# A depthwise wavelet convolution: the channel loop written out, fewer zeros by another engine, and filter tables stored in another order

## The chip, the cores and the metric

The kernel runs on one core of a Trainium2 chip. The metric is the device time of one execution in microseconds; a profiled execution gives the rows below.

## The reference

The input x is 8 x 96 x 224 x 224 in float32. It is normalised in 32 groups of three channels, a depthwise three-level Haar wavelet convolution is applied, and x is added back.

```python
x = x + conv(group_norm(x, groups=32))
# conv, per channel:
cur = x
for i in range(3):                       # levels
    co = haar2d(cur)                     # 4 sub-bands at half the size
    cur = co[:, :, 0]
    coeffs.append(dwconv5x5(co, wconv_w[i]) * wscale[i])
next_ll = 0
for i in (2, 1, 0):
    coeffs[i][:, :, 0] += next_ll
    next_ll = ihaar2d(coeffs[i])
return dwconv5x5(x, base_w) * base_scale + base_b + next_ll
```

## The kernel before

One channel is one period of some 21 us: its 8 x 224 x 224 plane lies in one of six slots of X as 112 partitions by 3,584. ScalarE normalises a channel, TensorE transposes it into S, ScalarE and VectorE split it into a high and a low half in float16 (XH, XL), and TensorE convolves it with banded filters (TW0, TW1, TW2) into O and A. VectorE adds O to X (line 544), GpSimd adds the coarser levels N1 and N2, and SyncE loads and stores planes in four parts. The banded filters come from three tables in device memory, which the kernel builds first: VectorE copies the padded filters ZP into EA (table 0) or EB (tables 1 and 2, one after the other in slots 3 to 5 of X), and SyncE stores them. SyncE starts the first TW loads when all three tables are stored and all memsets are done. The channels run as turns of six: turn 0 and the last turn are written out, the 14 turns between them are a loop on each engine.

Of the kernel before, what the change touches and what calls it, by code (L numbers as in the profile page):

```python
# [11 lines left out]
def build(nc, x, base_w, base_b, base_scale, wconv_w, wscale, ident_c, avg_c, haar0_c, haar1_c, out):  # L12
# [6 lines left out]
    GC = 3  # L19
    R = 16  # L20
# [8 lines left out]
    TURNS = C // SLOTS  # L29
# [7 lines left out]
    EDGE = 2 * 48  # L37
    PXE = PX + 2 * EDGE

# [9 lines left out]
    with ctx:  # L49
# [60 lines left out]
        spread = [sem(f"spread{lv}") for lv in range(LV)]  # L110
        table_in = [sem(f"table_in{lv}") for lv in range(LV)]
# [34 lines left out]
        def at(per, i, k, const=0):  # L146

            return i * (per * SLOTS) + (per * k + const)

        def wait(eng, s, value):  # L150
            if not isinstance(value, int) or value > 0:
                eng.wait_ge(s, value)

        def first_of(i, k):
            return isinstance(i, int) and i * SLOTS + k <= 0

        def past_end(i, k):
            return isinstance(i, int) and i * SLOTS + k >= C

        def group_of(i, k):  # L160
            return i * 2 + (k // GC)
# [4 lines left out]
        def pair(k, v):  # L166
            return (UNITS * k + v) % 2
# [7 lines left out]
        def _(sp):  # L175
            def held(value):
                return value if isinstance(value, int) else sp.compute_val(value)

            def held_address(elements, size):
                place = held(elements)  # L180
                held(place * size)
                return place

            def wait_held(s, value):
                value = held(value)
                if not isinstance(value, int) or value > 0:
                    sp.wait_ge(s, value)

# [3 lines left out]
            def x_place(i, k):  # L192
                return held_address((i * SLOTS + k) * (H * W), 4)

            def load_part(i, k, q, place):
                s = k % SLOTS

                wait_held(stored[q], (i * SLOTS + k - SLOTS + 1) * 16)
                sp.dma_start(X[0:P, s, q * PART:(q + 1) * PART], plane(x, place, q)).then_inc(x_in[s], 16)  # L199

            def store_part(i, k, q, place):
                s = k % SLOTS
                wait_held(xadd_done, at(PARTS, i, k, q + 1))
                sp.dma_start(plane(out, place, q), X[0:P, s, q * PART:(q + 1) * PART]).then_inc(stored[q], 16)

            def load_tw(i, k):
                b = k % 2
                place = [held_address((i * SLOTS + k) * (32 * n), 2) for n in (PX, PXE)]


                wait_held(o_done, at(UNITS, i, k, -UNITS))
# [10 lines left out]
                wait_held(l2_done, at(1, i, k, -1))  # L222
                for half in range(2):
                    half_tile(TW2, 2, half, 0)
                wait_held(l1_done, at(1, i, k, -1))
# [14 lines left out]
            for k in range(GC):  # L240
                for q in range(PARTS):
                    load_part(0, k, q, x_place(0, k))
# [10 lines left out]
            for k in range(GC, SLOTS):  # L253
                for q in range(PARTS):
                    load_part(0, k, q, x_place(0, k))


            def turn(i):
                for k in range(SLOTS):
                    if not past_end(i, k + 1):  # L260
                        load_tw(i, k + 1)
                    store = not first_of(i, k)
                    load = store and not past_end(i, k + 5)
                    out_place = x_place(i, k - 1) if store else 0
                    in_place = x_place(i, k + 5) if load else 0
                    for q in range(PARTS + 1):
                        if store and q < PARTS:
                            store_part(i, k - 1, q, out_place)
                        if load and q > 0:
                            load_part(i, k + 5, q - 1, in_place)  # L270

            turn(0)
            with sp.Fori(1, TURNS - 1) as i:
                turn(i)
            turn(TURNS - 1)
            for q in range(PARTS):
                store_part(TURNS, -1, q, x_place(TURNS, -1))
# [4 lines left out]
        def _(pool):  # L282
            nc.gpsimd.memset(X[0:C, 3:6, :], 0.0).then_inc(edges_clear, 1)
            for t in (TW0, TW1, TW2):
                nc.gpsimd.memset(t[:, :, :], 0.0).then_inc(pads_clear, 1)
            for t in (XH, XL):
                nc.gpsimd.memset(t[:, :, :, :], 0.0).then_inc(pads_clear, 1)
            for t in (XH1, XL1, XH2, XL2):
                nc.gpsimd.memset(t[:, :, :], 0.0).then_inc(pads_clear, 1)

            def n1_add(i, k):
                wait(pool, n1_evac, at(1, i, k, 1))
# [6 lines left out]
            def x_add(i, k):  # L299
                wait(pool, n1_ready, at(1, i, k, 1))  # L300
                wait(pool, fin, at(UNITS, i, k, UNITS))
                for q in range(PARTS):
                    v = X[0:P, k % SLOTS, q * PART:(q + 1) * PART].rearrange(
# [8 lines left out]
            def turn(i):  # L312
                for k in range(SLOTS):
                    if not first_of(i, k):
                        n1_add(i, k - 1)
                        x_add(i, k - 1)

            turn(0)
            with pool.Fori(1, TURNS - 1) as i:
                turn(i)  # L320
            turn(TURNS - 1)
            n1_add(TURNS, -1)
            x_add(TURNS, -1)

        @block.scalar
        def _(act):
            nc.scalar.memzero(ZP[:, :, :, :, :]).then_inc(pads_clear, 1)

            def high_t(i, k, g):
                wait(act, t_full, at(NG, i, k, g + 1))  # L330
                src = s_bank(g)[:, 0:4 * P].rearrange("p (j m) -> p j m", m=P)
                nc.scalar.activation(XH[:, k % 2, 4 * g:4 * g + 4, SHIFT:SHIFT + P], src, ACT.Copy).then_inc(t_high, 1)  # L332

            def high_1(i, k, h):
                n = 4 if h == 0 else NG - 4
                wait(act, h1_full, at(2, i, k, h + 1))
# [3 lines left out]
            def high_2(i, k):  # L340
                wait(act, h2_full, at(1, i, k, 1))
                src = S[0][:, 0:2 * P].rearrange("p (j m) -> p j m", m=P)
                nc.scalar.activation(XH2[:, :, SHIFT:SHIFT + P], src, ACT.Copy).then_inc(h2_high, 1)  # L343
# [5 lines left out]
            def normalise(i, k, n):  # L349
                wait(act, gn_ready, group_of(i, k) + 1)  # L350

                wait(act, t_full, at(NG, i, k - 1, NORM_GROUPS[n]))
                j0, j1 = NORM[n]
                src = X[0:P, k % SLOTS, :].rearrange("p (r j c) -> p j r c", r=R, c=16)[:, j0:j1, :, :]
# [3 lines left out]
            def n2_out(i, k):  # L358
                wait(act, l2_done, at(1, i, k, 1))
                wait(act, n1_ready, at(1, i, k))  # L360
                dst = N2[0:P, :].rearrange("p (r w) -> p r w", r=4)
                for b in range(2):
                    op = nc.scalar.activation(dst[:, :, 28 * b:28 * b + 28], bank_view(A[b], 4, 28)[0:P], ACT.Identity,  # L363
                                              scale=0.25 / (S_X * S_W), bias=bias[0:P, bass.ds(i * SLOTS + k, 1)])
                op.then_inc(n2_evac, 1)

            def n1_out(i, k):
                wait(act, l1_done, at(1, i, k, 1))
                wait(act, xadd_done, at(PARTS, i, k))
# [13 lines left out]
            for n in range(3):  # L383
                normalise(0, 0, n)
            act.wait_ge(pads_clear, 10)
            for g in range(NG):
                high_t(0, 0, g)

            def turn(i):
                for k in range(SLOTS):  # L390
                    more = not past_end(i, k + 1)
                    if not first_of(i, k):
                        n1_out(i, k - 1)
                    if more:
                        normalise(i, k + 1, 0)
                    for h in range(2):
                        high_1(i, k, h)
                    if more:
                        normalise(i, k + 1, 1)
                        for g in (0, 1):  # L400
                            high_t(i, k + 1, g)
                    high_2(i, k)
                    if more:
                        normalise(i, k + 1, 2)
                        for g in (2, 3):
                            high_t(i, k + 1, g)
                    n2_out(i, k)
                    if more:
                        for g in (4, 5, 6):
# [477 lines left out]
```

## Time and profile before

| what | before |
| --- | --- |
| median of 3 runs | 2127.27 us (2124.82 to 2127.78) |
| the profiled execution's own time | 2123.19 us |
| its span | 2121.4 us |
| TensorE busy | 1842.7 us, 87% |
| VectorE busy | 1512.7 us, 71% |
| ScalarE, GpSimd busy | 46%, 47% |
| DMA | 366.59 MB, 173 GB/s |
| instructions | 99805 |

Shares are of the span and average over the start, the loop and the end. "Issue" is time in which an engine waited for nothing that the profile shows. A wait for several semaphores is put down to the one that came last.

### The profile page before, as it was taken

The numbers are of one execution on the slowest core, as the hardware profiler recorded it, in microseconds if no ns is written. First come the engines' busy times: TensorE is split into PE (matmuls) and PEld (weight loads), VectorE is DVE, ScalarE is ACT, GpSimd is POOL, SyncE is SP. The second block draws the span as 40 slices with busy tenths as digits, with TensorE's granted clock in tenths as the row PEclk, the third lists the DMA queues.
The fourth block names the chain that finished last, engine by engine and source line by source line (L and its number), as shares of the span: only waits on it lengthen the run. The fifth ranks groups of instructions, "written<-read, shape, count | busy, mean of one in ns | idle before, by whom it ended". The sixth has DMA issues, their size and how long they took to land.

```text
span 2121.4 us, 99805 instructions
## 1 busy us (share of the span) xinstructions
PE 1842.7 (87%) x41696; PEld 1675.0 (79%) x41696; DVE 1512.7 (71%) x3294; ACT 967.1 (46%) x1669; POOL 993.9 (47%) x974
## 2 busy tenths in 40 slices
PE   0289998989989899897989989899898989989996
PEld 0178887878878788787878878788787878878886
DVE  9387876767767678676777767678676868767763
ACT  1244454545545445454545545444454545545542
POOL 5034553535444445353535444445353535545445
PEclk9999999999999999999999999999999999999998
DMA  6556666665656566565665656566565666666643
GB/s 178 173 153 192 186 179 175 180 190 159 190 157 187 153 190 180 165 176 161 182 188 156 195 152 186 159 190 179 170 188 161 188 175 173 180 174 178 189 124 100
DMA packets 148219, 366.59 MB, mean 173 GB/s; under 512 B 24608, under 2 KB 61472, under 8 KB 147488
## 3 DMA queue, kind: packets, MB, share of 16 engines
q1 hardware_dynamic: 147776, 360.00, 59.5%
q8 instruction: 361, 5.91, 1.2%
q14 instruction: 82, 0.67, 0.1%
HBM read 194.56 MB, written 165.35 MB: 170 GB/s over the span
## 4 chain that ended last, share of the span: by engine, by line
PE 49%; issue 15%; DVE 13%; DMA 11%; POOL 6%; ACT 3%; SPq 3%; ACTq 0%; DVEq 0%; POOLq 0%
PE O L650 27%; PE A L650 10%; PE S L643 9%; DMA out<-X 7%; POOL X L309 4%; DVE X L544 3%; DVE ST L480 3%; DMA X<-in_x 2%; DMA table<-X 2%; DVE XL L521 2%; POOL N L296 2%; DVE XL L528 1%; ACT XH L338 1%; ACT N L371 1%; SPq L199 1%
## 5 line engine op out<-in xcount | busy, mean ns | idle before, releaser
L650 PE MATMUL O<-TW,XH 64*128 64x96 f16 (+3 forms) x16128 | 1084.5, 218 | 74.7 <-issue 56.9
L650 PEld LDWEIGHTS O<-TW,XH 64*128 64x128 f16 (+1 forms) x16128 | 790.7, 96 | 159.3 <-issue 123.6
L650 PE MATMUL O<-TW,XL 64*128 64x96 f16 (+3 forms) x8064 | 839.8, 218 | 47.5 <-issue 47.5
L309 POOL TENSOR_TENSOR X<-X,N 112x448 f32<-112x448 f32 x768 | 769.6, 1043 | 14.3 <-POOL N L296 13.4
L296 POOL TENSOR_TENSOR N<-N 112x448 f32<-112x448 f32 x192 | 194.9, 1036 | 1108.3 <-ACT N L371 1108.3
L650 PEld LDWEIGHTS O<-TW,XL 64*128 64x128 f16 (+1 forms) x8064 | 527.5, 96 | 51.0 <-issue 50.7
L544 DVE SCALAR_TENSOR_TENSOR X<-O,X 112x448 f32<-112x448 f32 (+2 forms) x960 | 509.2, 572 | 43.3 <-PE O L650 39.2
L332 ACT ACTIVATE XH<-S 128x448 f16<-128x448 f32 x672 | 335.0, 543 | 364.1 <-PE S L643 289.7
L480 DVE BATCH_NORM_STATS2 ST<-X 112x6 f32<-112x448 f32 x768 | 438.1, 614 | 33.4 <-DMA X<-in_x 33.1
L521 DVE TENSOR_TENSOR XL<-S,XH 128x448 f16<-128x448 f32 x672 | 393.8, 618 | 76.1 <-ACT XH L332 67.8
L643 PE MATMUL S<-ident,XN 112*128 112x112 f32 x2688 | 341.3, 265 | 78.9 <-DVE XL L528 58.3
L650 PE MATMUL A<-TW,XH 64*128 64x80 f16 (+5 forms) x8256 | 405.7, 201 | 1.3 <-issue 1.3
L356 ACT ACTIVATE XN<-X,NB,RG 112x1024 f32<-112x1024 f32 (+1 forms) x288 | 398.6, 1385 | 2.0 <-DVE SQ L516 1.3
L528 DVE TENSOR_TENSOR XL<-S,XH 128x448 f16<-128x448 f32 x192 | 99.7, 561 | 394.0 <-ACT XH L338 394.0
L650 PE MATMUL A<-TW,XL 64*128 64x96 f16 (+6 forms) x4128 | 375.7, 201 | 0.0
L643 PEld LDWEIGHTS S<-ident,XN 112*128 112x128 f32 x2688 | 270.7, 142 | 109.1 <-DVE XL L528 59.9
L650 PEld LDWEIGHTS A<-TW,XH 64*128 64x128 f16 (+1 forms) x8256 | 348.8, 98 | 1.0 <-issue 0.9
L650 PEld LDWEIGHTS A<-TW,XL 64*128 64x128 f16 (+1 forms) x4128 | 253.6, 97 | 0.7 <-issue 0.7
L371 ACT ACTIVATE N<-A 112x448 f32<-112x448 f32 x192 | 93.9, 541 | 239.6 <-PE A L650 239.6
L363 ACT ACTIVATE N<-A,bias 112x112 f32<-112x112 f32 x192 | 57.6, 351 | 316.0 <-PE A L650 316.0
L338 ACT ACTIVATE XH<-S 128x448 f16<-128x448 f32 x192 | 84.7, 498 | 18.5 <-PE S L663 18.5
L343 ACT ACTIVATE XH<-S 128x224 f16<-128x224 f32 x96 | 34.3, 358 | 121.5 <-PE S L676 121.5
(56 smaller groups left out, 505.3 us busy)
## 6 DMA issues: line engine op xcount, KB each, us to landing
X<-in_x SPq DMA_DIRECT2D x384, 392.0 KB
out<-X SPq DMA_DIRECT2D x384, 392.0 KB
TW<-table SPq DMA_DIRECT2D x384, 72.0 KB
TW<-table SPq DMA_DIRECT2D x384, 30.0 KB
table<-X SPq DMA_DIRECT2D x2, 4032.0 KB, 20.1
table<-EA SPq DMA_DIRECT2D x1, 2880.0 KB, 15.6
XN<-in_wconv_w SPq DMA_DIRECT2D x1, 112.5 KB, 2.2
ident<-in_ident SPq DMA_DIRECT2D x1, 49.0 KB, 1.8
```

The source lines that it names most:

```text
L296: op = nc.gpsimd.tensor_tensor(v[:, :, a, :, :], v[:, :, a, :, :], n, ALU.add)
L309: op = nc.gpsimd.tensor_tensor(v[:, :, a, :, :], v[:, :, a, :, :], n, ALU.add)
L332: nc.scalar.activation(XH[:, k % 2, 4 * g:4 * g + 4, SHIFT:SHIFT + P], src, ACT.Copy).then_inc(t_high, 1)
L338: nc.scalar.activation(XH1[:, 4 * h:4 * h + n, SHIFT:SHIFT + P], src, ACT.Copy).then_inc(h1_high, 1)
L356: nc.scalar.activation(dst, src, ACT.Identity, scale=RG[0:P, 0:1], bias=NB[0:P, 0:1]).then_inc(norm_done, 1)
L371: op = nc.scalar.activation(N1[0:P, b * 4 * HC:(b + 1) * 4 * HC], A[b][0:P, 0:4 * HC], ACT.Copy, scale=0.5 / (S_X * S_W))
L480: op = nc.vector.bn_stats(ST[0:P, 8 * (k % GC) + c, :], X[0:P, k % SLOTS, c * PIECE:(c + 1) * PIECE])
L521: return nc.vector.tensor_tensor(XL[:, k % 2, 4 * g:4 * g + 4, SHIFT:SHIFT + P], src, XH[:, k % 2, 4 * g:4 * g + 4, SHIFT:SHIFT + P], ALU. ...
L528: nc.vector.tensor_tensor(XL1[:, 4 * h:4 * h + n, SHIFT:SHIFT + P], src, XH1[:, 4 * h:4 * h + n, SHIFT:SHIFT + P], ALU.subtract).then_inc( ...
L544: op = nc.vector.scalar_tensor_tensor(t, bank_view(O[pair(k, v)][b], 8, e1 - e0)[0:P], 1.0 / (S_X * S_W), t, ALU.mult, ALU.add)
L643: op = nc.tensor.transpose(bank[:, n * P:(n + 1) * P], XN[0:P, at_n:at_n + 128], ident[:, :])
L650: op = nc.tensor.matmul(bank, lhs, rhs, start=not begun[0], stop=True, skip_group_check=True)
```

## The change

The loop over turns goes on every engine: each of the 96 channels is written out, and all wait values, addresses and the bias column are constants. GpSimd's ten memsets go; ScalarE zeroes ZP, the two edges of each entry of EB, TW0 to TW2, only the margins of XH and XL, and XH1 to XL2. Tables are built and stored in the order 1, 0, 2, and of each the first 16 channels are one transfer and the other 80 a second one. The first TW loads wait for the first transfers alone; the input of channels 3 to 5 still waits for all. VectorE takes the statistics of channels 3 and 4 after channel 0 instead of before it and inside it.

```diff
@@ sync
-            sp.wait_ge(spread[0], 1)
-            sp.dma_start(table[0].ap(), EA[:, :]).then_inc(table_in[0], 16)
-            sp.wait_ge(spread[1], 1)
-            sp.dma_start(table[1].ap(), EB).then_inc(table_in[1], 16)
-            sp.wait_ge(spread[2], 1)
-            sp.dma_start(table[2].ap(), EB).then_inc(table_in[2], 16)
+            for lv, tile in ((1, EB), (0, EA), (2, EB)):
+                sp.wait_ge(spread[lv], 1)
+                for c0, c1, s in ((0, FIRST, table_first), (FIRST, C, table_in)):
+                    sp.dma_start(table[lv].ap()[c0:c1, :], tile[c0:c1, :]).then_inc(s[lv], 16)
+            sp.wait_ge(pads_clear, 12)
+            for lv in range(LV):
+                sp.wait_ge(table_first[lv], 16)
+            load_tw(0)
             for lv in range(LV):
                 sp.wait_ge(table_in[lv], 16)
-            sp.wait_ge(pads_clear, 9)
-            load_tw(0, 0)
...
-            turn(0)
-            with sp.Fori(1, TURNS - 1) as i:
-                turn(i)
-            turn(TURNS - 1)
+            for ch in range(C):
...
@@ gpsimd
-            nc.gpsimd.memset(X[0:C, 3:6, :], 0.0).then_inc(edges_clear, 1)
-            for t in (TW0, TW1, TW2):
-                nc.gpsimd.memset(t[:, :, :], 0.0).then_inc(pads_clear, 1)
-            for t in (XH, XL):
-                nc.gpsimd.memset(t[:, :, :, :], 0.0).then_inc(pads_clear, 1)
-            for t in (XH1, XL1, XH2, XL2):
-                nc.gpsimd.memset(t[:, :, :], 0.0).then_inc(pads_clear, 1)
@@ scalar
             nc.scalar.memzero(ZP[:, :, :, :, :]).then_inc(pads_clear, 1)
+            edges = EB.rearrange("c (e n) -> c e n", n=PXE)
+            for e0 in (0, EDGE + PX):
+                nc.scalar.memzero(edges[:, :, e0:e0 + EDGE]).then_inc(edges_clear, 1)
+            for t in (TW0, TW1, TW2):
+                nc.scalar.memzero(t[:, :, :]).then_inc(pads_clear, 1)
+            for t in (XH, XL):
+                for m0, m1 in ((0, SHIFT), (SHIFT + P, MCOL)):
+                    nc.scalar.memzero(t[:, :, :, m0:m1].rearrange("p b n m -> p (b n) m")).then_inc(pads_clear, 1)
+            for t in (XH1, XL1, XH2, XL2):
+                nc.scalar.memzero(t[:, :, :]).then_inc(pads_clear, 1)
@@ vector
-            dve.wait_ge(pads_clear, 10)
+            dve.wait_ge(pads_clear, 1)
...
+            dve.wait_ge(edges_clear, 2)
+            spread_table(1, EB)
             spread_table(0, EA)
-            dve.wait_ge(edges_clear, 1)
-            spread_table(1, EB)
...
+            dve.wait_ge(table_first[1], 16)
             dve.wait_ge(table_in[1], 16)
             spread_table(2, EB)
...
-            chan_stats(0, 3, 0, 8)
...
+                if ch == 0:
+                    chan_stats(3, 0, 8)
+                    chan_stats(4, 0, 8)
```

## Rows read from the trace of the kernel before

**Rows 1.** TensorE's waits, 225 to 1990 us: line, releaser, total us, times, longest us

```profile
PE O L650 <- issue: 103.6, 38, 5.2
```

**Rows 2.** TensorE's waits, 130 to 230 us, in the written-out first turn

```profile
PE A L650 <- issue: 0.6, 1, 0.6
PE O L650 <- issue: 0.3, 1, 0.3
```

**Rows 3.** The timeline of the start: start us, us, engine, line, what, idle before

```profile
6.06 24.09 DVE L445 TENSOR_SCALAR XN<-XN 96x75 f32<-96x75 f32 x16
...
29.49 0.43 POOL L289 MEMSET XL<- 128x288 f16 x1
...
68.31 6.29 DVE L474 COPY X<-ZP 96x480 f16<-96x480 f16 x32 [5.24 <-DMA table<-X]
...
92.63 1.72 SPq L214 DMA_DIRECT2D TW<-table  x4
...
98.59 0.31 PE L650 MATMUL O<-TW,XH 64*128 64x80 f16 x4 [17.07 <-DMA TW<-table]
```

More of the change, by code:

```diff
@@ L37, in build @@
     EDGE = 2 * 48
+    FIRST = 16
     PXE = PX + 2 * EDGE
@@ L110, in build @@
         spread = [sem(f"spread{lv}") for lv in range(LV)]
+        table_first = [sem(f"table_first{lv}") for lv in range(LV)]
         table_in = [sem(f"table_in{lv}") for lv in range(LV)]
@@ L144, in build, with at, past_end, group_of @@
         block = ctx.enter_context(nc.Block())
-        def at(per, i, k, const=0):
-            return i * (per * SLOTS) + (per * k + const)
+        def at(per, ch, const=0):
+            return per * ch + const
         def wait(eng, s, value):
-            if not isinstance(value, int) or value > 0:
+            if value > 0:
                 eng.wait_ge(s, value)
[L154 to L161, printed above, removed]
+        def past_end(ch):
+            return ch >= C
+        def group_of(ch):
+            return ch // GC
         def bank_view(bank, rows, cols):
             return bank[:, 0:rows * cols].rearrange("p (r w) -> p r w", r=rows)
-        def pair(k, v):
-            return (UNITS * k + v) % 2
+        def pair(ch, v):
+            return (UNITS * ch + v) % 2
         S_OF = {"h1a": 0, "h1b": 1, "t0": 0, "t1": 1, "h2": 0, "t2": 1, "t3": 0, "t4": 1, "t5": 0, "t6": 1}
@@ L175, in _, with x_place, load_part, store_part @@
         def _(sp):
[L176 to L187, printed above, removed]
             def plane(t, place, q):
                 return bass.AP(t.tensor, place + q * PART, [[FREE, RB], [C * H * W, B], [1, PART]])
[L192 to L198, printed above, removed]
+            def x_place(ch):
+                return ch * (H * W)
+            def load_part(ch, q, place):
+                s = ch % SLOTS
+                wait(sp, stored[q], (ch - SLOTS + 1) * 16)
                 sp.dma_start(X[0:P, s, q * PART:(q + 1) * PART], plane(x, place, q)).then_inc(x_in[s], 16)
-            def store_part(i, k, q, place):
-                s = k % SLOTS
-                wait_held(xadd_done, at(PARTS, i, k, q + 1))
+            def store_part(ch, q, place):
+                s = ch % SLOTS
+                wait(sp, xadd_done, at(PARTS, ch, q + 1))
                 sp.dma_start(plane(out, place, q), X[0:P, s, q * PART:(q + 1) * PART]).then_inc(stored[q], 16)
[L206 to L211, printed above, removed]
+            def load_tw(ch):
+                b = ch % 2
+                place = [ch * (32 * n) for n in (PX, PXE)]
+                wait(sp, o_done, at(UNITS, ch, -UNITS))
                 for r2 in range(4):
@@ L220, in half_tile @@
                     sp.dma_start(tile[64 * half:64 * half + 64, b, row * 48:row * 48 + n], src).then_inc(tw_in[b], 16)
-                wait_held(l2_done, at(1, i, k, -1))
+                wait(sp, l2_done, at(1, ch, -1))
                 for half in range(2):
                     half_tile(TW2, 2, half, 0)
-                wait_held(l1_done, at(1, i, k, -1))
+                wait(sp, l1_done, at(1, ch, -1))
                 for half in range(2):
@@ L239, in _ @@
             sp.dma_start(bias[:, :], base_b.partition_broadcast(128)).then_inc(consts_in, 16)
-            for k in range(GC):
+            for ch in range(GC):
                 for q in range(PARTS):
-                    load_part(0, k, q, x_place(0, k))
-            sp.wait_ge(spread[0], 1)
-            sp.dma_start(table[0].ap(), EA[:, :]).then_inc(table_in[0], 16)
-            sp.wait_ge(spread[1], 1)
-            sp.dma_start(table[1].ap(), EB).then_inc(table_in[1], 16)
-            sp.wait_ge(spread[2], 1)
@@ L249, in _ @@
+            load_tw(0)
             for lv in range(LV):
                 sp.wait_ge(table_in[lv], 16)
-            sp.wait_ge(pads_clear, 9)
-            load_tw(0, 0)
-            for k in range(GC, SLOTS):
+            for ch in range(GC, SLOTS):
                 for q in range(PARTS):
[L255 to L270, printed above, removed]
@@ L272, in _ @@
-            turn(0)
-            with sp.Fori(1, TURNS - 1) as i:
-                turn(i)
-            turn(TURNS - 1)
+                    load_part(ch, q, x_place(ch))
+            for ch in range(C):
+                if not past_end(ch + 1):
+                    load_tw(ch + 1)
+                store = ch > 0
+                load = store and not past_end(ch + 5)
+                out_place = x_place(ch - 1) if store else 0
+                in_place = x_place(ch + 5) if load else 0
+                for q in range(PARTS + 1):
+                    if store and q < PARTS:
+                        store_part(ch - 1, q, out_place)
+                    if load and q > 0:
+                        load_part(ch + 5, q - 1, in_place)
@@ L282, in _, with n1_add @@
         def _(pool):
[L283 to L292 removed]
+            def n1_add(ch):
+                wait(pool, n1_evac, at(1, ch, 1))
                 v = N1[0:P, :].rearrange("p (r two c d) -> p r two c d", two=2, c=QC, d=2)
@@ L297, in n1_add, with x_add @@
                 op.then_inc(n1_ready, 1)
-            def x_add(i, k):
-                wait(pool, n1_ready, at(1, i, k, 1))
-                wait(pool, fin, at(UNITS, i, k, UNITS))
+            def x_add(ch):
+                wait(pool, n1_ready, at(1, ch, 1))
+                wait(pool, fin, at(UNITS, ch, UNITS))
                 for q in range(PARTS):
-                    v = X[0:P, k % SLOTS, q * PART:(q + 1) * PART].rearrange(
+                    v = X[0:P, ch % SLOTS, q * PART:(q + 1) * PART].rearrange(
                         "p (r two c d) -> p r two c d", two=2, c=HC, d=2)
@@ L310, in x_add @@
                     op.then_inc(xadd_done, 1)
[L312 to L323, printed above, removed]
+            for ch in range(C):
+                if ch > 0:
+                    n1_add(ch - 1)
+                    x_add(ch - 1)
+            n1_add(C - 1)
+            x_add(C - 1)
         @block.scalar
@@ L347, in _, with normalise, n2_out @@
             NORM_GROUPS = (2, 4, NG)
-            def normalise(i, k, n):
-                wait(act, gn_ready, group_of(i, k) + 1)
-                wait(act, t_full, at(NG, i, k - 1, NORM_GROUPS[n]))
+            def normalise(ch, n):
+                wait(act, gn_ready, group_of(ch) + 1)
+                wait(act, t_full, at(NG, ch - 1, NORM_GROUPS[n]))
                 j0, j1 = NORM[n]
-                src = X[0:P, k % SLOTS, :].rearrange("p (r j c) -> p j r c", r=R, c=16)[:, j0:j1, :, :]
+                src = X[0:P, ch % SLOTS, :].rearrange("p (r j c) -> p j r c", r=R, c=16)[:, j0:j1, :, :]
                 dst = XN[0:P, j0 * 256:j1 * 256].rearrange("p (j r c) -> p j r c", r=R, c=16)
                 nc.scalar.activation(dst, src, ACT.Identity, scale=RG[0:P, 0:1], bias=NB[0:P, 0:1]).then_inc(norm_done, 1)
-            def n2_out(i, k):
-                wait(act, l2_done, at(1, i, k, 1))
-                wait(act, n1_ready, at(1, i, k))
+            def n2_out(ch):
+                wait(act, l2_done, at(1, ch, 1))
+                wait(act, n1_ready, at(1, ch))
                 dst = N2[0:P, :].rearrange("p (r w) -> p r w", r=4)
@@ L363, in n2_out, with n1_out @@
                     op = nc.scalar.activation(dst[:, :, 28 * b:28 * b + 28], bank_view(A[b], 4, 28)[0:P], ACT.Identity,
-                                              scale=0.25 / (S_X * S_W), bias=bias[0:P, bass.ds(i * SLOTS + k, 1)])
+                                              scale=0.25 / (S_X * S_W), bias=bias[0:P, ch:ch + 1])
                 op.then_inc(n2_evac, 1)
-            def n1_out(i, k):
-                wait(act, l1_done, at(1, i, k, 1))
-                wait(act, xadd_done, at(PARTS, i, k))
+            def n1_out(ch):
+                wait(act, l1_done, at(1, ch, 1))
+                wait(act, xadd_done, at(PARTS, ch))
                 for b in range(2):
@@ L383, in _ @@
             for n in range(3):
-                normalise(0, 0, n)
-            act.wait_ge(pads_clear, 10)
+                normalise(0, n)
+            act.wait_ge(pads_clear, 12)
             for g in range(NG):
[L387 to L409, printed above, removed]
-                            high_t(i, k + 1, g)
-                    if k % GC == 1 and not past_end(i, k + 2):
-                        root(group_of(i, k) + 1)
-            turn(0)
-            with act.Fori(1, TURNS - 1) as i:
-                turn(i)
-            turn(TURNS - 1)
-            n1_out(TURNS, -1)
+                high_t(0, g)
+            for ch in range(C):
+                more = not past_end(ch + 1)
+                if ch > 0:
+                    n1_out(ch - 1)
+                if more:
+                    normalise(ch + 1, 0)
+                for h in range(2):
+                    high_1(ch, h)
+                if more:
+                    normalise(ch + 1, 1)
+                    for g in (0, 1):
+                        high_t(ch + 1, g)
+                high_2(ch)
+                if more:
+                    normalise(ch + 1, 2)
+                    for g in (2, 3):
+                        high_t(ch + 1, g)
+                n2_out(ch)
+                if more:
+                    for g in (4, 5, 6):
+                        high_t(ch + 1, g)
+                if ch % GC == 1 and not past_end(ch + 2):
+                    root(group_of(ch) + 1)
+            n1_out(C - 1)
         @block.vector
@@ L511, in stats_scale @@
                 step(nc.vector.tensor_scalar(SQ[0:P, 5:6], SQ[0:P, 5:6], -0.5 * S_X, 1.5 * S_X, ALU.mult, ALU.add), group, 7)
-                wait(dve, norm_done, at(3, i, k))
+                wait(dve, norm_done, at(3, ch))
                 step(nc.vector.tensor_tensor(RG[0:P, :], SQ[0:P, 4:5], SQ[0:P, 5:6], ALU.mult), group, 8)
@@ L516, in stats_scale, with low_t, low_1 @@
                 nc.vector.memset(SQ[0:P, 6:7], 0.0).then_inc(gn_ready, 1)
-            def low_t(i, k, g):
-                wait(dve, t_high, at(NG, i, k, g + 1))
+            def low_t(ch, g):
+                wait(dve, t_high, at(NG, ch, g + 1))
                 src = s_bank(g)[:, 0:4 * P].rearrange("p (j m) -> p j m", m=P)
-                return nc.vector.tensor_tensor(XL[:, k % 2, 4 * g:4 * g + 4, SHIFT:SHIFT + P], src,
-                                               XH[:, k % 2, 4 * g:4 * g + 4, SHIFT:SHIFT + P], ALU.subtract)
-            def low_1(i, k, h):
+                return nc.vector.tensor_tensor(XL[:, ch % 2, 4 * g:4 * g + 4, SHIFT:SHIFT + P], src,
+                                               XH[:, ch % 2, 4 * g:4 * g + 4, SHIFT:SHIFT + P], ALU.subtract)
+            def low_1(ch, h):
                 n = 4 if h == 0 else NG - 4
-                wait(dve, h1_high, at(2, i, k, h + 1))
+                wait(dve, h1_high, at(2, ch, h + 1))
                 src = S[h][:, 0:n * P].rearrange("p (j m) -> p j m", m=P)
@@ L529, in low_1, with low_2 @@
                                         XH1[:, 4 * h:4 * h + n, SHIFT:SHIFT + P], ALU.subtract).then_inc(h1_low, 1)
-            def low_2(i, k):
-                wait(dve, h2_high, at(1, i, k, 1))
+            def low_2(ch):
+                wait(dve, h2_high, at(1, ch, 1))
                 src = S[0][:, 0:2 * P].rearrange("p (j m) -> p j m", m=P)
@@ L535, in low_2, with final @@
                                         ALU.subtract).then_inc(h2_low, 1)
-            def final(i, k, v):
-                wait(dve, o_done, at(UNITS, i, k, v + 1))
-                wait(dve, fin, at(UNITS, i, k, v))
+            def final(ch, v):
+                wait(dve, o_done, at(UNITS, ch, v + 1))
+                wait(dve, fin, at(UNITS, ch, v))
                 e0, e1 = REACH[v]
                 for b in range(2):
-                    t = X[0:P, k % SLOTS, b * 8 * W:(b + 1) * 8 * W].rearrange("p (r w) -> p r w", r=8)[:, :, e0:e1]
-                    op = nc.vector.scalar_tensor_tensor(t, bank_view(O[pair(k, v)][b], 8, e1 - e0)[0:P],
+                    t = X[0:P, ch % SLOTS, b * 8 * W:(b + 1) * 8 * W].rearrange("p (r w) -> p r w", r=8)[:, :, e0:e1]
+                    op = nc.vector.scalar_tensor_tensor(t, bank_view(O[pair(ch, v)][b], 8, e1 - e0)[0:P],
                                                         1.0 / (S_X * S_W), t, ALU.mult, ALU.add)
                 op.then_inc(fin, 1)
+            dve.wait_ge(edges_clear, 2)
+            spread_table(1, EB)
             spread_table(0, EA)
-            dve.wait_ge(edges_clear, 1)
-            spread_table(1, EB)
-            for k in range(GC):
-                op = chan_stats(0, k, 0, 8)
+            for ch in range(GC):
+                op = chan_stats(ch, 0, 8)
             stats_mean(op, 0)
@@ L561, in _ @@
             for g in range(NG):
-                low_t(0, 0, g).then_inc(t_low, 1)
-            chan_stats(0, 3, 0, 8)
-            def turn(i):
-                for k in range(SLOTS):
-                    more = not past_end(i, k + 1)
-                    stats = not past_end(i, k + 4)
-                    fresh = k % GC == 1 and not past_end(i, k + 2)
-                    for h in range(2):
-                        low_1(i, k, h)
-                    final(i, k, 0)
-                    if more:
-                        for g in (0, 1):
-                            low_t(i, k + 1, g).then_inc(t_low, 1)
-                    if stats:
-                        chan_stats(i, k + 4, 0, 2)
-                    low_2(i, k)
-                    if stats:
-                        chan_stats(i, k + 4, 2, 3)
-                    final(i, k, 1)
-                    if stats:
-                        chan_stats(i, k + 4, 3, 5)
-                    final(i, k, 2)
-                    if more:
-                        for g in (2, 3):
-                            low_t(i, k + 1, g).then_inc(t_low, 1)
-                    if stats:
-                        last = chan_stats(i, k + 4, 5, 8)
-                    if fresh:
-                        stats_mean(last, group_of(i, k) + 1)
-                    final(i, k, 3)
-                    final(i, k, 4)
-                    if more:
-                        op = low_t(i, k + 1, 4)
-                        if fresh:
-                            op = take_mean(group_of(i, k) + 1)
-                            op.then_inc(t_low, 1)
-                            wait(dve, t_low, at(NG, i, k + 1, 5))
-                            op = nc.vector.memset(SQ[0:P, 7:8], 0.0)
-                            stats_var(op, group_of(i, k) + 1)
-                        else:
-                            op.then_inc(t_low, 1)
-                        low_t(i, k + 1, 5).then_inc(t_low, 1)
-                        op = low_t(i, k + 1, 6)
-                        if fresh:
-                            take_var(group_of(i, k) + 1).then_inc(var_ready, 1)
-                            op = nc.vector.memset(SQ[0:P, 7:8], 0.0)
-                        op.then_inc(t_low, 1)
-                        if fresh:
-                            stats_scale(i, k + 2, group_of(i, k) + 1)
@@ L613, in _ @@
-            turn(0)
-            with dve.Fori(1, TURNS - 1) as i:
-                turn(i)
-            turn(TURNS - 1)
+                low_t(0, g).then_inc(t_low, 1)
+            for ch in range(C):
+                more = not past_end(ch + 1)
+                stats = ch > 0 and not past_end(ch + 4)
+                fresh = ch % GC == 1 and not past_end(ch + 2)
+                for h in range(2):
+                    low_1(ch, h)
+                final(ch, 0)
+                if more:
+                    for g in (0, 1):
+                        low_t(ch + 1, g).then_inc(t_low, 1)
+                if stats:
+                    chan_stats(ch + 4, 0, 2)
+                low_2(ch)
+                if stats:
+                    chan_stats(ch + 4, 2, 3)
+                final(ch, 1)
+                if stats:
+                    chan_stats(ch + 4, 3, 5)
+                final(ch, 2)
+                if more:
+                    for g in (2, 3):
+                        low_t(ch + 1, g).then_inc(t_low, 1)
+                if stats:
+                    last = chan_stats(ch + 4, 5, 8)
+                if fresh:
+                    stats_mean(last, group_of(ch) + 1)
+                final(ch, 3)
+                final(ch, 4)
+                if more:
+                    op = low_t(ch + 1, 4)
+                    if fresh:
+                        op = take_mean(group_of(ch) + 1)
+                        op.then_inc(t_low, 1)
+                        wait(dve, t_low, at(NG, ch + 1, 5))
+                        op = nc.vector.memset(SQ[0:P, 7:8], 0.0)
+                        stats_var(op, group_of(ch) + 1)
+                    else:
+                        op.then_inc(t_low, 1)
+                    low_t(ch + 1, 5).then_inc(t_low, 1)
+                    op = low_t(ch + 1, 6)
+                    if fresh:
+                        take_var(group_of(ch) + 1).then_inc(var_ready, 1)
+                        op = nc.vector.memset(SQ[0:P, 7:8], 0.0)
+                    op.then_inc(t_low, 1)
+                    if fresh:
+                        stats_scale(ch + 2, group_of(ch) + 1)
+                if ch == 0:
+                    chan_stats(3, 0, 8)
+                    chan_stats(4, 0, 8)
@@ L623, in average, with free_for_t, transposes @@
                 return nc.tensor.matmul(S[1][0:P, place:place + 1], avg[:, :], src, start=True, stop=True)
-            def free_for_t(i, k, g):
+            def free_for_t(ch, g):
                 if g < 2:
-                    return h1_low, at(2, i, k - 1, g + 1)
+                    return h1_low, at(2, ch - 1, g + 1)
                 if g == 2:
-                    return t_low, at(NG, i, k, 2)
+                    return t_low, at(NG, ch, 2)
                 if g == 3:
-                    return h2_low, at(1, i, k - 1, 1)
-                return t_low, at(NG, i, k, g - 1)
-            def transposes(i, k, g, averaged=None):
-                wait(pe, norm_done, at(3, i, k, (1, 1, 2, 2, 3, 3, 3)[g]))
-                s, value = free_for_t(i, k, g)
+                    return h2_low, at(1, ch - 1, 1)
+                return t_low, at(NG, ch, g - 1)
+            def transposes(ch, g, averaged=None):
+                wait(pe, norm_done, at(3, ch, (1, 1, 2, 2, 3, 3, 3)[g]))
+                s, value = free_for_t(ch, g)
                 wait(pe, s, value)
@@ L652, in add, with haar_1 @@
                 return op
-            def haar_1(i, k):
-                wait(pe, t_low, at(NG, i, k, NG))
+            def haar_1(ch):
+                wait(pe, t_low, at(NG, ch, NG))
                 for h in range(2):
@@ L665, in haar_1, with haar_2 @@
                     op.then_inc(h1_full, 1)
-            def haar_2(i, k):
-                wait(pe, h1_low, at(2, i, k, 2))
-                if not past_end(i, k + 1):
-                    wait(pe, t_low, at(NG, i, k + 1, 1))
+            def haar_2(ch):
+                wait(pe, h1_low, at(2, ch, 2))
+                if not past_end(ch + 1):
+                    wait(pe, t_low, at(NG, ch + 1, 1))
                 for part, t in enumerate((XH1, XL1)):
@@ L681, in _, with weights @@
             TOP, BOTTOM, ALL = slice(0, 64), slice(64, 128), slice(0, 128)
-            def weights(tile, k, rows, r0, r1, part, c0, c1):
-                return tile[rows, k % 2, :].rearrange("p (r a c) -> p r a c", a=2, c=24)[:, r0:r1, part, c0:c1]
+            def weights(tile, ch, rows, r0, r1, part, c0, c1):
+                return tile[rows, ch % 2, :].rearrange("p (r a c) -> p r a c", a=2, c=24)[:, r0:r1, part, c0:c1]
             def columns(v):
@@ L763, in level_2 @@
                         yield add(bank_view(A[bank], 4, 28)[:, :, a0 - 28 * bank:a1 - 28 * bank], lhs,
-                                  weights(TW2, k, rows, 4 * row, 4 * row + 4, wp, a0 - c0 + 4, a1 - c0 + 4), begun[bank])
+                                  weights(TW2, ch, rows, 4 * row, 4 * row + 4, wp, a0 - c0 + 4, a1 - c0 + 4), begun[bank])
             def side_by_side(one, other):
@@ L769, in side_by_side, with period @@
                 return pair
-            def period(i, k):
-                more = not past_end(i, k + 1)
-                fresh = k % GC == 1 and not past_end(i, k + 2)
+            def period(ch):
+                more = not past_end(ch + 1)
+                fresh = ch % GC == 1 and not past_end(ch + 2)
                 begun = [[[False], [False]] for _ in range(UNITS)]
-                pe.wait_ge(tw_in[k % 2], (i * 3 + (k // 2) + 1) * (16 * TWN))
-                if first_of(i, k):
+                pe.wait_ge(tw_in[ch % 2], (ch // 2 + 1) * (16 * TWN))
+                if ch == 0:
@@ L803, in period @@
[L803 to L812 removed]
+                wait(pe, fin, at(UNITS, ch, -1))
@@ new lines, in period @@
+                outer(ch, 0, begun[0])
+                if ch > 0:
+                    outer_1(ch - 1)
+                inner(ch, 0, begun[0])
+                haar_1(ch)
+                own(ch, 0, begun[0]).then_inc(o_done, 1)
+                if more:
+                    transposes(ch + 1, 0)
+                    transposes(ch + 1, 1)
+                wait(pe, fin, at(UNITS, ch, 0))
+                own(ch, 1, begun[1])
+                haar_2(ch)
+                outer(ch, 1, begun[1])
+                wait(pe, fin, at(UNITS, ch, 1))
@@ new lines, in period @@
+                outer(ch, 2, begun[2])
+                inner(ch, 1, begun[1]).then_inc(o_done, 1)
+                inner(ch, 2, begun[2])
+                own(ch, 2, begun[2]).then_inc(o_done, 1)
+                if more:
+                    transposes(ch + 1, 2)
+                    transposes(ch + 1, 3)
+                wait(pe, fin, at(UNITS, ch, 2))
+                own(ch, 3, begun[3])
+                outer(ch, 3, begun[3])
+                begun2 = [[False], [False]]
+                wait(pe, h2_low, at(1, ch, 1))
@@ L813, in period @@
+                wait(pe, n1_evac, at(1, ch))
+                side_by_side(level_2(ch, 0, TOP, 0, 0, begun2), level_2(ch, 0, BOTTOM, 1, 32, begun2))
+                inner(ch, 3, begun[3]).then_inc(o_done, 1)
+                wait(pe, fin, at(UNITS, ch, 3))
+                outer(ch, 4, begun[4])
+                top, bottom = side_by_side(level_2(ch, 1, TOP, 0, 16, begun2), level_2(ch, 1, BOTTOM, 1, 48, begun2))
                 top.then_inc(top_done, 1)
                 bottom.then_inc(bottom_done, 1)
-                inner(i, k, 4, begun[4])
@@ L816, in period @@
-                wait(pe, bottom_done, at(6, i, k, 6))
-                for op in level_2(i, k, 1, TOP, 1, 16, begun2):
+                inner(ch, 4, begun[4])
+                wait(pe, bottom_done, at(6, ch, 6))
+                for op in level_2(ch, 1, TOP, 1, 16, begun2):
                     pass
                 op.then_inc(l2_done, 1)
-                own(i, k, 4, begun[4]).then_inc(o_done, 1)
+                own(ch, 4, begun[4]).then_inc(o_done, 1)
                 if more:
-                    transposes(i, k + 1, 4, group_of(i, k) + 1 if fresh else None)
-                    transposes(i, k + 1, 5)
+                    transposes(ch + 1, 4, group_of(ch) + 1 if fresh else None)
+                    transposes(ch + 1, 5)
@@ L824, in period @@
                 begun1 = [[False], [False]]
-                wait(pe, n2_evac, at(1, i, k, 1))
-                own_1(i, k, range(4), begun1)
+                wait(pe, n2_evac, at(1, ch, 1))
+                own_1(ch, range(4), begun1)
                 if more:
-                    transposes(i, k + 1, 6, group_of(i, k) + 1 if fresh else None)
-                own_1(i, k, range(4, NG), begun1)
+                    transposes(ch + 1, 6, group_of(ch) + 1 if fresh else None)
+                own_1(ch, range(4, NG), begun1)
@@ L835, in _ @@
             for g in range(NG):
-                transposes(0, 0, g)
-            def turn(i):
-                for k in range(SLOTS):
-                    period(i, k)
-            turn(0)
-            with pe.Fori(1, TURNS - 1) as i:
-                turn(i)
-            turn(TURNS - 1)
-            outer_1(TURNS, -1)
+                transposes(0, g)
+            for ch in range(C):
+                period(ch)
+            outer_1(C - 1)
 def kernel(x, L0_conv_base_w, L0_conv_base_b, L0_conv_base_scale, L0_conv_wconv_w, L0_conv_wscale):
```

106 lines of the change are left out of this document (38 added, 68 removed).

## The prediction

> In the steady state TensorE sets the pace. A channel takes about 21 us, and in the looped channels TensorE waits 103.6 us for nothing that the profile shows ("issue"), in 38 waits [rows 1]. The first six channels are the same code without the loop, and a stretch of 100 us there has two such waits, 0.9 us together [rows 2]. The 38 waits therefore belong to the loop's 13 back edges, about 8 us each. Written out, the kernel has no back edge. The instructions that do the work stay the same, so I count about 100 us as removed, nearly all on the critical path, because VectorE and ScalarE have room to follow.
>
> The start is a second, separate gain. The first convolution matmul comes at 98.6 us, after a wait for the tables [rows 3]. VectorE's sixteen small multiplies on line 445 end at 30.2 us, together with GpSimd's last memset at 29.9 us [rows 3]. I read that as the memsets holding VectorE up; on ScalarE the zeros should free about 20 us. The spread of table 2 waits until 68.3 us for table 1 to be stored from the same buffer, and 18 us more pass from its end to the first load of TW [rows 3]. With table 1 first and 16 channels moved ahead, I expect the spread of table 2 to start near 48 us and the first matmul near 66 us, 32 us sooner. The later half of this is partly lost: channel 1's TW and the inputs of channels 3 to 5 queue behind the rest of the tables, and VectorE's statistics of channels 3 and 4 now stand together. I keep 30 us of it.
>
> Sum: 2127 - 102 - 32 + 2 is about 1995 us.
>
> The strongest way to the other side: the engines cannot take in straight code as fast as the loop, and every one of 96 channels gets a wait like the longest one of 5.2 us [rows 1], which adds 500 us and takes back 100, so that the time is about 2490 us. The straight first channels speak against it.
>
> I predict 1995 us, between 1968 and 2020. Chance of faster by over 0.2%: 0.95; within 0.2%: 0.02; slower by over 0.2%: 0.03.

## The result and the profile after

| kernel | median | ratio to before, 95% interval |
| --- | --- | --- |
| before | 2126.05 us | |
| changed | 2004.24 us (2000.89 to 2008.23) | 0.9428 [0.9405, 0.9451] |

The profiled execution took 2006.58 us, its span was 2004.8 us; before, the span was 2121.4 us. To divide the 116.6 us between the two spans, take one event that both traces have in every channel, ScalarE's pair of N1 outputs, and read the first and the last of it. First the kernel before, from its timeline (start us, us, engine, line, what, idle before):

```profile
129.79 0.98 ACT L371 ACTIVATE N<-A 112x448 f32<-112x448 f32 x2 [1.51 <-PE A L650]
...
2105.89 0.98 ACT L371 ACTIVATE N<-A 112x448 f32<-112x448 f32 x2 [3.08 <-PE A L650]
```

Then the same of the changed kernel:

```profile
105.30 0.98 ACT L352 ACTIVATE N<-A 112x448 f32<-112x448 f32 x2 [5.08 <-PE A L624]
...
1989.32 0.98 ACT L352 ACTIVATE N<-A 112x448 f32<-112x448 f32 x2 [3.08 <-PE A L624]
```

The start brings the first one 24.5 us forward. From the first to the last it takes 1884.0 us instead of 1976.1 us, 92.1 us less. What follows the last one takes 15.5 us in both.

For the first of these stretches, the changed kernel's answer to [rows 1], TensorE's waits from 225 to 1990 us (total us, times, longest us):

```profile
PE S L617 <- DVE XL L504: 55.4, 80, 0.7
PE A L624 <- issue: 11.7, 21, 1.2
PE O L624 <- issue: 11.5, 20, 1.4
...
PE S L617 <- issue: 2.3, 2, 1.6
PE S L597 <- issue: 1.3, 1, 1.3
...
PE S L637 <- issue: 0.4, 1, 0.4
```

The issue waits fall from 103.6 us to 27.2 us, and none is over 1.6 us. So the straight code has small waits of its own. The wait for VectorE's low halves, 44.5 us before in the same stretch, is 11 us longer.

Of the 38 issue waits before, 26 are long and come in pairs, 125 to 130 us apart: one pair at each of the 13 back edges, the jumps from the end of the loop to its beginning. The pairs last 6.1 to 9.0 us and add up to 96.9 us. One back edge in the kernel before, in its table by stretches (stretch, us, busy us and count of each engine, granted clock, DMA share, GB/s):

```profile
320.00:344.90 24.90, 23.62 (x524) 21.62 (x518) 20.30 (x51) 12.33 (x23) 10.06 (x10) 1.00 0.67 195
344.90:352.00 7.10, 0.79 (x18) 0.56 (x19) 0.54 (x1) 0.00 (x0) 0.00 (x0) 0.78 0.69 192
352.00:356.00 4.00, 4.00 (x85) 3.03 (x82) 0.00 (x0) 1.93 (x3) 0.88 (x1) 0.54 0.35 84
356.00:360.00 4.00, 4.00 (x52) 3.59 (x50) 3.36 (x7) 2.94 (x6) 3.84 (x5) 1.00 0.08 23
```

and in its timeline there:

```profile
348.97 0.32 PE L650 MATMUL O<-TW,XH 64*128 64x80 f16 x4 [4.04 <-issue]
...
351.85 0.26 PE L650 MATMUL O<-TW,XL 64*128 64x96 f16 x1 [2.27 <-issue]
```

TensorE stands for 4.04 and 2.27 us, and the first 4 us after that run at a granted clock of 0.54, close to the lower level of 1.2 GHz, before it is 1.00 again. About 0.46 x 4 = 1.8 us are lost to that; the same 4 us behind the other twelve back edges stand at 0.50 to 0.60, which makes some 24 us in all, and TensorE's busy time fell by 23.6 us (1842.7 to 1819.1 us) for the same 41696 matmuls. Together: 76.4 us of issue waits and 23.6 us of busy time go, 10.9 us of waits for VectorE come, which makes about 89 of the 92 us; the two stretches of 225 to 1990 us do not hold the same channels, so this is an estimate.

The start, in the changed kernel's timeline, answers to [rows 3], whose first TW row goes on, in the kernel before, with

```profile
94.39 2.54 SPq L220 DMA_DIRECT2D TW<-table  x4
```

The changed kernel:

```profile
6.05 1.89 DVE L421 TENSOR_SCALAR XN<-XN 96x75 f32<-96x75 f32 x16
...
45.38 6.28 DVE L450 COPY X<-ZP 96x480 f16<-96x480 f16 x32 [4.54 <-DMA table<-X]
...
60.77 8.12 SPq L199 DMA_DIRECT2D TW<-table  x4
68.94 4.99 SPq L205 DMA_DIRECT2D TW<-table  x4
...
76.33 0.32 PE L624 MATMUL O<-TW,XH 64*128 64x80 f16 x4 [17.74 <-DMA TW<-table]
...
102.79 0.31 PE L624 MATMUL O<-TW,XH 64*128 64x80 f16 x4 [2.43 <-DMA TW<-table]
```

The 16 multiplies take 1.89 us instead of 24.09 us, and the spread of table 2 starts 22.9 us sooner. The first TW load is issued 31.9 us sooner, but the eight TW loads now take 13.1 us to issue (8.12 and 4.99 us) instead of 4.3 us (1.72 and 2.54 us), so that the first convolution matmul is only 22.3 us sooner. The matmul at 102.79 us begins channel 1 and waits 2.43 us for its TW.

### The profile page after: what moved, and what is told of

The parts are those of the page before. It is cut to its first block, busy times and chain, and to the rows that moved or that the text cites. A ratio compares the mean times of both kernels' runs of the same rounds, so it can differ in the third digit from the quotient of the medians.

```text
span 2004.8 us, 93435 instructions
## 1 busy us (share of the span) xinstructions
PE 1819.1 (91%) x41696; PEld 1656.3 (83%) x41696; DVE 1492.1 (74%) x3294; ACT 978.1 (49%) x1682; POOL 963.7 (48%) x964
## 4 chain that ended last, share of the span: by engine, by line
issue 52%; POOL 48%; POOLq 0%
POOL X L283 38%; POOL N L270 10%; POOLq L153 0%; POOLq L49 0%; POOLq L270 0%; POOLq L850 0%
## 5 line engine op out<-in xcount | busy, mean ns | idle before, releaser
L624 PE MATMUL O<-TW,XH 64*128 64x96 f16 (+3 forms) x16128 | 1072.3, 217 | 30.4 <-DMA TW<-table 20.2
L624 PEld LDWEIGHTS O<-TW,XH 64*128 64x128 f16 (+1 forms) x16128 | 782.1, 95 | 111.8 <-issue 71.9
L624 PE MATMUL O<-TW,XL 64*128 64x96 f16 (+3 forms) x8064 | 826.6, 216 | 3.9 <-issue 3.9
L624 PEld LDWEIGHTS O<-TW,XL 64*128 64x128 f16 (+1 forms) x8064 | 517.6, 96 | 5.8 <-issue 5.6
L624 PE MATMUL A<-TW,XH 64*128 64x80 f16 (+5 forms) x8256 | 399.9, 198 | 7.8 <-issue 7.6
L624 PE MATMUL A<-TW,XL 64*128 64x96 f16 (+6 forms) x4128 | 368.7, 198 | 5.8 <-issue 5.4
L624 PEld LDWEIGHTS A<-TW,XH 64*128 64x128 f16 (+1 forms) x8256 | 340.6, 96 | 8.5 <-issue 8.3
L624 PEld LDWEIGHTS A<-TW,XL 64*128 64x128 f16 (+1 forms) x4128 | 244.4, 96 | 8.9 <-issue 8.9
```

The costliest lines, as they stand in the source:

```text
L624: op = nc.tensor.matmul(bank, lhs, rhs, start=not begun[0], stop=True, skip_group_check=True)
```

## The experiments

The theory: the loop's back edges on TensorE are the main cause, about four fifths of the gain, and GpSimd's memsets holding up VectorE most of the rest. Rivals: back edges or computed waits of other engines; the shared semaphore instead of the memsets themselves; the 16 channels moved ahead.

**All loops written out, start as before.** On each of the five engines:

```diff
-            with pe.Fori(1, TURNS - 1) as i:
+            for i in range(1, TURNS - 1):
                 turn(i)
```

> The kernel before with its 14 looped turns written out on all five engines, and nothing else: the start (zeros, table order, statistics) is as before. Theory A, the 13 back edges cost TensorE about 7 us net each: the stretch from the first to the last N1 output of ScalarE falls from 1976 us by about 92 us, the start stays at 98.6 us, and the time is about 2034 us (2025 to 2045). Rival B, the back edges are hidden and the gain comes from the start: 2120 to 2128 us.

Measured: 2027.71 us, ratio 0.9521 [0.9498, 0.9545], about 102 us less. In its trace the stretch from the first to the last N1 output shrinks by 93 us. TensorE's waits in it, 225 to 1990 us:

```profile
PE S L643 <- DVE XL L528: 56.1, 81, 0.7
PE O L650 <- issue: 12.5, 20, 1.5
PE A L650 <- issue: 9.7, 15, 1.0
```

The loop is the main cause: rival B falls. Medians and traces differ by some 9 us, since one profiled run stands on each side: that of the kernel before lies 6 us under its median here, that of this kernel 3 us above.

**TensorE's loop alone written out.** The edit above for `pe` only; the other four keep their loops and computed waits.

> The kernel before with the loop written out on TensorE alone; the other four engines keep their loops and computed wait values. Theory A1, the gap is TensorE's own: nearly all of the 92 us is there, about 2034 us (2028 to 2050), and TensorE's issue waits between 225 and 1990 us fall from 103.6 us to under 35 us. Rival A2, TensorE stands because other engines go round their loops or compute their waits: the time stays above 2090 us, and TensorE has a wait of 3 us or more on another engine every 126 us.

Measured: 2042.68 us, ratio 0.9615 [0.9578, 0.9653], about 82 us less. Its waits of TensorE, 225 to 1990 us:

```profile
PE S L643 <- DVE XL L528: 62.7, 78, 2.0
PE O L650 <- issue: 13.4, 22, 1.5
PE A L650 <- issue: 9.0, 14, 1.5
PE S L643 <- DVE GM L495: 7.0, 10, 0.8
```

The long issue waits are gone with TensorE's loop alone, so they are its own, and A2 falls. The edit takes away TensorE's back edges and its own computed waits at once; that the long waits stood at the back edges alone speaks for the former. The other engines' loops account for the rest, 20 us by the ratios and 11 us by the traces, where the stretch from the first to the last N1 output shrinks by 82 us here and by 93 us with all loops written out; the two waits for VectorE are then 10.3 us longer (62.7 and 7.0 us against 56.1 and 3.3 us).

**The new start alone, all loops kept.** The changes of the sync, gpsimd, scalar and vector parts of the diff up to channel 0, with the loops as before.

> The kernel before with the new start alone (zeros on ScalarE, tables 1, 0, 2 with the first 16 channels ahead, statistics of channels 3 and 4 after channel 0); all loops stay. Theory: the two parts add, so the start gives the 24.5 us by which channel 0's N1 output moved, and the time is about 2101.5 us (2096 to 2107). Rival: the start is worth more or less with loops behind it, because the looped kernel has gaps in which a late start is made up: 2115 us or more.

Measured: 2108.56 us, ratio 0.9903 [0.9876, 0.9929], about 21 us less. The wait of TensorE in the loop, 225 to 1990 us, is what it was:

```profile
PE O L658 <- issue: 103.0, 39, 5.2
```

The two parts add: 0.9521 x 0.9903 = 0.9429, and the whole change measured 0.9428. The time is a little above the forecast span of 2096 to 2107 us; the runs of before beside it spread over 10 us (2124.09 to 2133.74 us). In its trace the first N1 output comes 23.4 us sooner, but the stretch from there to the last one is 7.8 us longer than before. So that a part of the start's gain is lost again behind it, as the rival has it, is not ruled out, though its 2115 us were not reached.

**The changed kernel with the memsets back on GpSimd,** VectorE waiting for ZP and the edges alone, and ScalarE zeroing only ZP:

```diff
+            nc.gpsimd.memset(X[0:C, 3:6, :], 0.0).then_inc(edges_clear, 1)
+            for t in (TW0, TW1, TW2):
+                nc.gpsimd.memset(t[:, :, :], 0.0).then_inc(pads_clear, 1)
...
-            nc.scalar.memzero(ZP[:, :, :, :, :]).then_inc(pads_clear, 1)
+            nc.scalar.memzero(ZP[:, :, :, :, :]).then_inc(zp_clear, 1)
...
-            dve.wait_ge(pads_clear, 1)
+            dve.wait_ge(zp_clear, 1)
```

> The changed kernel with the ten memsets back on GpSimd (full tiles, as before) and a semaphore of its own for ZP, so that VectorE waits for ScalarE's zeros of ZP and for the edges but not for GpSimd's other memsets. Theory: a GpSimd memset holds up VectorE's multiplies themselves; the 16 multiplies that took 1.9 us take 20 us or more again, the first convolution matmul comes some 15 to 20 us later, and the time is about 2020 us (2014 to 2026). Rival: only the wait on the shared semaphore cost time, so the multiplies stay near 2 to 4 us and the time is within 4 us of the changed kernel's 2004 us.

Measured: 2024.15 us, ratio 0.9507 [0.9485, 0.9529], 20 us above the changed kernel by the medians, 17 us by the ratios. From its timeline:

```profile
6.08 24.06 DVE L420 TENSOR_SCALAR XN<-XN 96x75 f32<-96x75 f32 x16
...
29.48 0.43 POOL L272 MEMSET XL<- 128x288 f16 x1
...
94.61 0.32 PE L623 MATMUL O<-TW,XH 64*128 64x80 f16 x4 [16.26 <-DMA TW<-table]
```

The multiplies take 24.06 us again although VectorE waits for none of those memsets before them, and the first convolution matmul comes 18.3 us later. The memsets themselves hold VectorE up; the semaphore does not explain it. In the kernel before, the wait for all memsets stands right behind these multiplies, and the last memset ended at 29.9 us, so the wait alone would have held VectorE nearly as long; both had to go.

**The changed kernel with each table in one transfer,** order 1, 0, 2 kept:

```diff
-                for c0, c1, s in ((0, FIRST, table_first), (FIRST, C, table_in)):
-                    sp.dma_start(table[lv].ap()[c0:c1, :], tile[c0:c1, :]).then_inc(s[lv], 16)
+                sp.dma_start(table[lv].ap(), tile[:, :]).then_inc(table_in[lv], 16)
```

> The changed kernel with each table stored in one transfer, in the same order 1, 0, 2; the first TW loads wait for all three whole tables. Theory: moving 16 channels ahead gives back what it wins, because the first TW loads then share the DMA engines with the other 80 channels (the four TW0 loads took 8.1 us to issue instead of 1.7 us); without it the first TW load is issued near 74 us instead of 60.8 us, the first convolution matmul comes at 78 to 82 us instead of 76.3 us, and the time is 2002 to 2011 us. Rival: the first part ahead is worth the 9 us by which the TW loads were issued sooner, or more: 2013 us or above, and the first matmul after 85 us.

Measured: 2004.79 us, ratio 0.9434 [0.9399, 0.9470]; the changed kernel has 0.9428. Its timeline:

```profile
42.04 6.29 DVE L447 COPY X<-ZP 96x480 f16<-96x480 f16 x32 [1.17 <-DMA table<-X]
...
69.52 1.70 SPq L199 DMA_DIRECT2D TW<-table  x4
71.25 2.53 SPq L205 DMA_DIRECT2D TW<-table  x4
...
75.44 0.31 PE L620 MATMUL O<-TW,XH 64*128 64x80 f16 x4 [20.18 <-DMA TW<-table]
```

Moving 16 channels ahead brings nothing. Without it the TW loads are issued 8.8 us later, but in 4.2 us instead of 13.1 us. In the changed kernel, the second transfer of table 2, 3360 KB, was issued between 51.7 and 53.9 us and took 22.8 us to land, so it was still under way while the TW loads were issued. The first matmul without it comes even 0.9 us sooner than in the changed kernel. My own forecast of 78 to 82 us for it missed that whole transfers also let the spread of table 2 begin 3.3 us sooner.

## Why the prediction was right

The time of 2004.24 us lies in the range of 1968 to 2020 us, 9 us above the 1995 us named.

**The loop.** The prediction said that the waits without a visible cause ("issue"), 103.6 us on TensorE, belong to the loop's 13 back edges, the jumps from its end to its beginning, about 8 us each, and that about 102 us would go with the loop written out as straight code. This is the main cause of the outcome: with all loops written out and nothing else changed the kernel took 2027.71 us, about 102 us less (ratio 0.9521), and with TensorE's loop alone written out 2042.68 us, about 82 us less. So the gap is TensorE's own; the other engines' loops add 11 us (traces) to 20 us (ratios). Before, the trace has two long waits at each of the 13 back edges, 96.9 us of the 103.6 us; in the changed kernel no issue wait is over 1.6 us. The argument from the first six channels, which were straight code already, held for the long waits. That the size came out near was luck in part, since three terms that it left out partly cancel. First, 27.2 us of short issue waits stay in straight code; the prediction let almost none stay, although its own rows of 0.9 us in 100 us make 16 us in the same 1765 us. Second, TensorE's waits for VectorE's low halves grow by 11 us. Third, TensorE's busy time falls by 23.6 us, because behind each back edge it had run 4 us at a granted clock of 0.50 to 0.60. The traces of the two kernels give the loop 92 us, 10 us less than forecast: by so much the stretch from ScalarE's first N1 output to its last one shrank, from 1976.1 to 1884.0 us.

**The zeros.** The prediction read VectorE's multiplies, which ended with the last memset, as held up by the memsets, worth about 20 us. Right: they fell from 24.09 to 1.89 us, and with the memsets put back on GpSimd, and no wait on them before the multiplies, they took 24.06 us and the kernel 17 to 20 us more. In the Trainium skill the page "SBUF — State Buffer", section "Who interferes with whom", says that a VectorE instruction in a two-port mode and a GpSimd instruction exclude each other, the second waiting until the first is done. The 24.06 us beside GpSimd's memsets and the 1.89 us without them agree; in which mode the multiplies ran no trace shows.

**The tables.** Here a term was mis-sized. The prediction had the spread of table 2 start near 48 us and the first convolution matmul near 66 us, 32 us sooner. The spread started at 45.4 us, but the matmul at 76.3 us, 22.3 us sooner. The step that failed is the one from the first 16 channels in memory to TW on the chip: issuing the eight TW loads took 13.1 us instead of 4.3 us while the other 80 channels of the last table were still being stored. With each table stored in one transfer the matmul came at 75.4 us and the kernel took 2004.79 us, so this part of the change is worth nothing measurable. The new start alone, with the loops kept, took 2108.56 us, about 21 us less, where the prediction kept 30 us; these 9 us would be the whole difference between 1995 and 2004 us. The traces divide it otherwise: there the start brings the first N1 output forward by 24.5 us, 5.5 us less than was kept, and the loop falls short by 10 us, while the two spans lie 5 us less apart than the medians. How the 9 us divide between loop and start is therefore open; that the tables' step was mis-sized is not.

**The other side.** Straight code that cannot keep up with the engines did not happen: no issue wait of TensorE from 225 to 1990 us was longer than 1.6 us, where the prediction's rival needed 5.2 us in each of 96 channels. (Its price of 2490 us is 2127 + 500 - 100 us less the start's 30 us, which the sentence does not name.)

## What to carry to other kernels

Where a kernel has a loop, compare a stretch of it with a written-out stretch of the same work, and look for waits that no other engine ends, at the loop's period: here two waits at each of 13 back edges came to 97 us, and some 4 us near half the clock behind each to another 24 us; net of what came in addition, writing the loop out gained 92 us. Put zeros that are needed early on an engine that is idle and not in the way of the one on the critical path. Before a part of a transfer is moved ahead, ask what the loads that depend on it will then share the DMA engines with.

## What the runs showed of the hardware

A back edge of TensorE's loop cost 6.1 to 9.0 us of standing, in two waits. At the one near 345 us these were 4.04 and 2.27 us, and about 1.8 us more were lost in 4 us at a granted clock of 0.54. The Trainium skill's page "Runtime: NRT & Kernel Launch", section "Instruction fetch mechanics", says that a taken branch to a place outside the two pages that an engine holds must fetch the target first. The traces agree: the long waits vanish when TensorE's loop alone is written out, at the same matmuls, and instructions arrive in the gaps. From 344.9 to 352 us, across that back edge, the queue for instructions moved (queue, kind: packets, MB, share of 16 engines)

```profile
q8 instruction: 2, 0.03, 1.7%
```

two packets of 16 KB, one landing in each gap. So it is at every back edge: in all 26 long waits such a packet lands during the wait, and TensorE goes on 1.3 to 1.9 us after. The short waits end in the same way, the other 12 in the kernel before and the 41 of 0.25 us or more in the changed one, each 1.3 to 1.6 us after a packet of this queue landed, all from 225 to 1990 us, though these packets start only every 5 to 6 us. That TensorE was waiting for its instructions, in the loop and, briefly, in straight code, is read from this timing; no run changed the loading alone.

GpSimd's memsets held a VectorE instruction for longer than any one of them lasted. In the kernel before, the multiplies of line 445 that began before 9.5 us were (ns: shortest, median, longest):

```profile
L445 DVE TENSOR_SCALAR XN<-XN x3: 20765/20835/20935, 6.1 to 6.3; 96x75 f32<-96x75 f32 x3
```

They began at 6.1 to 6.3 us and ended at 27.0 to 27.1 us, right behind the memset of XL:

```profile
0.74 9.05 POOL L283 MEMSET X<- 96x10752 f32 x1 [0.29 <-POOLq L881]
9.74 3.69 POOL L285 MEMSET TW<- 128x1536 f16 x3
13.37 6.82 POOL L287 MEMSET XH<- 128x8064 f16 x1
20.13 6.82 POOL L287 MEMSET XL<- 128x8064 f16 x1
26.89 1.16 POOL L289 MEMSET XH<- 128x1152 f16 x1
```

So VectorE did not get its turn at any of the five places, from 9.8 to 20.2 us, where one of these memsets followed another. Behind the memset of XL it did: the next multiplies, begun at 27.0 to 28.3 us, took 1.0 to 1.1 us each, about as long as one of the memsets of 1.15 us that ran beside them. What made the difference stays open.
